# A coupled scan with six small operations of each step on GpSimd

### What is the reference?

```python
def _derivative(q, p, drive, coupling, bias):
    i_couple = jnp.tanh(q) @ coupling.T
    dq = q - q ** 3 / 3.0 - p + drive + i_couple + bias
    dp = EPSILON * (q + ALPHA - BETA * p)
    return (dq, dp)

def _rk4_step(q, p, drive, coupling, bias):
    dq1, dp1 = _derivative(q, p, drive, coupling, bias)
    dq2, dp2 = _derivative(q + 0.5 * DT * dq1, p + 0.5 * DT * dp1, drive, coupling, bias)
    dq3, dp3 = _derivative(q + 0.5 * DT * dq2, p + 0.5 * DT * dp2, drive, coupling, bias)
    dq4, dp4 = _derivative(q + DT * dq3, p + DT * dp3, drive, coupling, bias)
    q_next = q + DT / 6.0 * (dq1 + 2 * dq2 + 2 * dq3 + dq4)
    p_next = p + DT / 6.0 * (dp1 + 2 * dp2 + 2 * dp3 + dp4)
    return (clip(q_next), clip(p_next))

x = x + attention(scan(_rk4_step, cond, cond, x))
x = x + experts(gru(cond, x))
```

### Which lines change?

Six VectorE operations of each step leave VectorE and are done by GpSimd as eight: the difference of the two tanh (`left`), its sum of pairs (`left2`) and the weighted sum (`rest16`, now two adds); the sum `R` of stage 2; and the sums of the states `S1` and `S2` (`S2` now two adds). VectorE's multiply-adds by 2 become adds, `R` of stage 2 as the `R` of stage 0 plus the drive. Three new semaphores hand values over; the waits on the values that GpSimd makes are in stage 2 and stage 3.

```diff
     m.U = sb("U", [P, 4, 3, S8])
     m.T16, m.T32 = two("T16_", [P, 4, S8], F16), two("T32_", [P, 4, S8])
     m.left, m.left2, m.rest16 = sb("left", [P, 4, S8]), sb("left2", [P, 2, S8]), sb("rest16", [P, S8], BF16)
+    m.left3, m.S12 = sb("left3", [P, S8]), sb("S12", [P, 2, S8])
     m.R = sb("R", [P, 2, 2, S8])
     m.t1 = sb("t1", [P, 2, S8])
     m.t2, m.W, m.Y, m.NX, m.S1, m.S2, m.S3 = (sb(f"pair_{n}", [P, 2, S8]) for n in range(7))
@@ -208,6 +209,7 @@
         sem(n) for n in ("qk_mm", "v_mm", "s_mm", "pt_mm", "av_mm", "avt_mm", "out_mm", "gi_mm"))
     q_sb, k_sb, v_sb, exp_sb, pt_sb, av_sb, at_sb, gi_sb = (
         sem(n) for n in ("q_sb", "k_sb", "v_sb", "exp_sb", "pt_sb", "av_sb", "at_sb", "gi_sb"))
+    r0_ready, left_ready, sums = sem("r0_ready"), sem("left_ready"), sem("sums")
     nmax_ready, rsum_ready, x2_ready = sem("nmax_ready"), sem("rsum_ready"), sem("x2_ready")
     v_in = [sem(f"v_in{i}") for i in range(2)]
     wo_loaded = [sem(f"wo_loaded{i}") for i in range(2)]
@@ -476,6 +478,35 @@
                 attention(k)
                 gru_inputs(k)
 
+        @block.gpsimd
+        def _(pool):
+            tt = nc.gpsimd.tensor_tensor
+            for u in range(T + 1):
+
+                pool.wait_ge(t32_ready, u + 1)
+                tt(m.left[:], m.T32[(u + 1) % 2][:], m.T16[(u + 1) % 2][:], ALU.subtract).then_inc(left_ready, 1)
+                pool.wait_ge(left_ready, 3 * u + 1)
+                tt(m.left2[:], m.left[:, 0:2, :], m.left[:, 2:4, :], ALU.add).then_inc(left_ready, 1)
+                pool.wait_ge(left_ready, 3 * u + 2)
+                tt(m.left3[:], m.left2[:, 1, :], m.left2[:, 0, :], ALU.add).then_inc(left_ready, 1)
+                pool.wait_ge(left_ready, 3 * u + 3)
+                if u:
+                    pool.wait_ge(rest_done, u)
+                tt(m.rest16[:], m.left3[:], m.left2[:, 1, :], ALU.add).then_inc(rest_ready, 1)
+                if u == T:
+                    continue
+                par, i = ring(u)
+
+                pool.wait_ge(r0_ready, u + 1)
+                tt(m.R[:, 1, :, :], m.R[:, 0, :, :], m.drive_a[par][:, i, :, :], ALU.add).then_inc(sums, 1)
+                pool.wait_ge(v_ready, 4 * u + 2)
+                tt(m.S1[:], m.U[:, 1, 0:3:2, :], m.Z[par][:, i, :, :], ALU.subtract).then_inc(sums, 1)
+                pool.wait_ge(sums, 4 * u + 2)
+                pool.wait_ge(v_ready, 4 * u + 3)
+                tt(m.S12[:], m.S1[:], m.U[:, 2, 0:3:2, :], ALU.add).then_inc(sums, 1)
+                pool.wait_ge(sums, 4 * u + 3)
+                tt(m.S2[:], m.S12[:], m.U[:, 2, 0:3:2, :], ALU.add).then_inc(sums, 1)
+
         @block.vector
         def _(dve):
             vec = nc.vector
@@ -592,44 +623,31 @@
                     if zc:
                         after(zc)
                     t1 = square(z)
-                    r = step(tt(m.R[:, 0, :, :], da, zp, ALU.add))
+                    tt(m.R[:, 0, :, :], da, zp, ALU.add).then_inc(r0_ready, 1)
                 if before:
                     fma(hidden(m, u - LAG), pair(m.a2), -0.5, pair(m.a1h)).then_inc(h_full, 1)
                 if fhn:
                     t2 = cubic(z, t1)
-                    after(r)
+                    dve.wait_ge(r0_ready, u + 1)
                     w = step(fma(m.W[:], both(p), -DT / 2 * PSCALE, m.R[:, 0, :, :]))
                 if before:
                     dve.wait_ge(h_full, u - LAG)
                     tt(pair(m.h_lo), hidden(m, u - LAG), pair(m.h_hi), ALU.subtract).then_inc(h_lo_ready, 1)
-                left = 0
-                if fhn or u == T:
-                    dve.wait_ge(t32_ready, u + 1)
-                    left = step(tt(m.left[:], m.T32[(u + 1) % 2][:], m.T16[(u + 1) % 2][:], ALU.subtract))
                 if fhn:
                     after(t2, w)
                     base = step(fma(U[:, 1, 1:3, :], m.t2[:], DT / 2, m.W[:]))
-                return left, base if fhn else 0, r if fhn else 0
-
-            def stage1(u, v, left, r):
+                return base if fhn else 0
+
+            def stage1(u, v):
                 fhn, gru = u < T, v is not None
                 par, i = ring(u)
-                base = s1 = 0
-                if fhn or u == T:
-                    after(left)
-                    pairs = step(tt(m.left2[:], m.left[:, 0:2, :], m.left[:, 2:4, :], ALU.add))
+                base = 0
                 if fhn:
                     Us = U[:, 1, 0:3:2, :]
                     dve.wait_ge(v_ready, 4 * u + 2)
                     t1 = square(Us[:, 0, :])
-                    after(r)
                     w = step(fma(m.W[:], both(Us[:, 1, :]), -DT / 2 * PSCALE, m.R[:, 0, :, :]))
                     t2 = cubic(Us[:, 0, :], t1)
-                    s1 = step(tt(m.S1[:], Us, m.Z[par][:, i, :, :], ALU.subtract))
-                if fhn or u == T:
-                    after(pairs)
-                    fma(m.rest16[:], m.left2[:, 1, :], 2.0, m.left2[:, 0, :]).then_inc(rest_ready, 1)
-                if fhn:
                     after(t2, w)
                     base = step(fma(U[:, 2, 1:3, :], m.t2[:], DT / 2, m.W[:]))
                 if gru:
@@ -638,22 +656,19 @@
                         dve.wait_ge(gi_sb, 6 * (v // TW) + 4)
                     tt(m.gpre[:, 0:2, :].rearrange("p g n -> p (g n)"), rz[:, 0:2 * S8], m.gi[v // TW % 2][:, v % TW, 0:2 * S8], ALU.add
                        ).then_inc(gate_pre, 1)
-                return base, s1
-
-            def stage2(u, v, s1):
+                return base
+
+            def stage2(u, v):
                 fhn, gru = u < T, v is not None
                 par, i = ring(u)
-                base = s2 = late = 0
+                base = late = 0
                 if fhn:
                     Us = U[:, 2, 0:3:2, :]
-                    r = step(fma(m.R[:, 1, :, :], m.drive_a[par][:, i, :, :], 2.0, m.Z[par][:, i, :, :]))
                     dve.wait_ge(v_ready, 4 * u + 3)
                     t1 = square(Us[:, 0, :])
-                    after(r)
+                    dve.wait_ge(sums, 4 * u + 1)
                     w = step(fma(m.W[:], both(Us[:, 1, :]), -DT * PSCALE, m.R[:, 1, :, :]))
                     t2 = cubic(Us[:, 0, :], t1)
-                    after(s1)
-                    s2 = step(fma(m.S2[:], Us, 2.0, m.S1[:]))
                     after(t2, w)
                     base = step(fma(U[:, 3, 1:3, :], m.t2[:], DT, m.W[:]))
                 if fhn or u == T:
@@ -663,15 +678,16 @@
                     dve.wait_ge(n_done, v + 1)
                     dve.wait_ge(gate_act, 2 * v + 1)
                     step(stt(out=m.rn[:], in0=m.gate[:, 0, :], scalar=1.0, in1=nb[:, 0:S8], op0=ALU.add, op1=ALU.mult))
-                return base, s2, late, count[0]
-
-            def stage3(u, v, s2, late, rn):
+                return base, late, count[0]
+
+            def stage3(u, v, late, rn):
                 fhn, gru = u < T, v is not None
                 par, i = ring(u)
                 base = 0
                 if fhn:
                     Us = U[:, 3, 0:3:2, :]
-                    after(s2, late)
+                    after(late)
+                    dve.wait_ge(sums, 4 * u + 4)
                     s3 = step(fma(m.S3[:], m.S2[:], THIRD, m.late[par][:, i, :, :]))
                 if gru:
                     after(rn)
@@ -700,22 +716,22 @@
             dve.sem_inc(t32_ready, 1)
             for u in range(T + LAG + 1):
                 v = gru_step(u)
-                left, base, r = stage0(u, v)
+                base = stage0(u, v)
                 attention(4 * u)
                 if u < T:
                     after(base)
                     argument(U[:, 1, 0, :], DT / 2, U[:, 1, 1, :], 4 * u)
-                base, s1 = stage1(u, v, left, r)
+                base = stage1(u, v)
                 attention(4 * u + 1)
                 if u < T:
                     after(base)
                     argument(U[:, 2, 0, :], DT / 2, U[:, 2, 1, :], 4 * u + 1)
-                base, s2, late, rn = stage2(u, v, s1)
+                base, late, rn = stage2(u, v)
                 attention(4 * u + 2)
                 if u < T:
                     after(base)
                     argument(U[:, 3, 0, :], DT, U[:, 3, 1, :], 4 * u + 2)
-                base = stage3(u, v, s2, late, rn)
+                base = stage3(u, v, late, rn)
                 attention(4 * u + 3)
                 if u < T:
                     after(base)
```

### Where does the old version spend its time?

One profiled execution on the slowest core, in us unless ns is written; L12 is line 12 of the kernel. 1 busy time (PEld: TensorE's weight loads), 2 busy tenths in 40 slices (PEclk: granted clock), 3 DMA queues, 4 the chain that ended last, 5 costly groups with the idle time before them and its releaser, 6 DMA issues. The chain is left out here.

```text
span 1596.1 us, 63596 instructions
## 1 busy us (share of the span) xinstructions
PE 1280.2 (80%) x22048; PEld 1030.0 (65%) x22048; DVE 1189.6 (75%) x10830; ACT 743.9 (47%) x4108; POOL 64.8 (4%) x77
## 2 busy tenths in 40 slices
PE   2335888899999999999999999999878646798860
PEld 1224666677787777778777777877767644355540
DVE  7999777799999999998998999898333443523323
ACT  2333444465665666656565665665444323112320
POOL 0000000000000000000000000000000000430016
PEclk9999999999999999999999999999999755899985
DMA  5000122222222222222222222222222002116854
GB/s 202 1 2 22 56 71 62 61 68 72 77 78 77 70 70 78 77 72 68 75 66 67 73 77 66 75 71 70 80 86 68 7 2 87 53 60 201 249 173 119
DMA packets 86361, 124.10 MB, mean 78 GB/s; under 512 B 16608, under 2 KB 59424, under 8 KB 85408
## 3 DMA queue, kind: packets, MB, share of 16 engines
q1 hardware_dynamic: 82976, 111.74, 23.4%
q0 software_dynamic: 3072, 8.39, 1.7%
HBM read 98.05 MB, written 13.63 MB: 70 GB/s over the span
## 5 line engine op out<-in xcount | busy, mean ns | idle before, releaser
L462 ACT ACTIVATE T<-U 128x8 f16<-128x8 f32 x1024 | 214.3, 209 | 416.3 <-DVE U L495 401.2
L255 PE MATMUL bank<-T,C_hi 128*128 128x4 f16 x4096 | 263.5, 169 | 163.0 <-ACT T L462 148.2
L255 PEld LDWEIGHTS bank<-T,C_hi 128*128 128x128 f16 x4096 | 192.8, 101 | 271.0 <-ACT T L462 232.6
L267 PE MATMUL bank<-h_hi,Whh_lo 128*128 128x64 f16 (+1 forms) x3072 | 254.2, 190 | 45.9 <-DVE h_hi L495 45.7
L267 PE MATMUL bank<-h_hi,Whh_hi 128*128 128x64 f16 (+1 forms) x3072 | 254.2, 190 | 0.0
L267 PEld LDWEIGHTS bank<-h_hi,Whh_lo 128*128 128x128 bf16 x3072 | 203.9, 98 | 53.1 <-DVE h_hi L495 52.6
L267 PEld LDWEIGHTS bank<-h_hi,Whh_hi 128*128 128x128 f16 x3072 | 206.9, 99 | 0.4
L463 ACT ACTIVATE T<-U 128x8 f32<-128x8 f32 x1024 | 197.3, 193 | 0.0
L267 PE MATMUL bank<-h_lo,Whh_hi 128*128 128x64 bf16 (+1 forms) x3072 | 174.4, 189 | 0.0
L495 DVE SCALAR_TENSOR_TENSOR U<-bank,U 128x8 f32<-128x8 f32 x768 | 124.7, 162 | 23.4 <-PE bank L255 14.2
L507 DVE SCALAR_TENSOR_TENSOR pair<-t,U 128x16 f32<-128x16 f32 x768 | 134.2, 175 | 0.1
(11 more groups left out here) (192 smaller groups left out, 3054.2 us busy)
## 6 DMA issues: line engine op xcount, KB each, us to landing
wbuf<-in_wqkv SPq DMA_DIRECT2D x128, 384.0 KB, 3.5
wo<-in_wo SPq DMA_DIRECT2D x128, 128.0 KB, 2.2
wgu<-in_wgu SPq DMA_DIRECT2D x32, 352.0 KB, 4.5
V<-vrow SPq DMA_DIRECT2D x512, 16.0 KB, 2.4
wdn<-in_wdn SPq DMA_DIRECT2D x32, 176.0 KB
x_exchange<-V SPq DMA_DIRECT2D x4, 1024.0 KB, 13.8
xe<-x_exchange SPq DMA_DIRECT2D x32, 128.0 KB, 2.6
y_exchange<-y SPq DMA_DIRECT2D x32, 128.0 KB, 4.5
```

The costliest lines, as they stand in the source:

```text
L255: last = mm(bank[:, B * mo:B * mo + B], w[:, k, P * mo:P * mo + P], x[:, B * k:B * k + B], start=(start and mo == 0 and k == 0), stop=(sto ...
L267: last = mm(copies[:, :, at + B * mo:at + B * mo + B], w[:, k, D * g + P * mo:D * g + P * mo + P], x[:, B * k:B * k + B].unsqueeze(1).broa ...
L462: f(m.T16[u % 2][:, SLOT[s], :], m.U[:, s, 0, :], ACT.Tanh).then_inc(t16_ready, 1)
```

### How long did it take before?

| | before |
|---|---|
| median of 3 runs | 1594.84 us |
| the profiled execution | 1598.21 us, its span 1596.1 us |
| TensorE (PE) busy | 1280.2 us, 80% |
| VectorE (DVE) busy | 1189.6 us, 75%, 10830 instructions |
| ScalarE (ACT) busy | 743.9 us, 47% |
| GpSimd (POOL) busy | 64.8 us, 4%, 77 instructions |
| VectorE busy from 360 to 1180 us (both recurrences run) | 728.4 us of 820 |

### Did it help?

Run time stayed within half a per cent, down by 0.3%.

The changed kernel took 1592.87 us (median of 20 runs, 1588.63 to 1597.46), the kernel before 1598.03 us (20 runs, 1594.01 to 1601.29). The ratio is 0.997 with a 95% interval of 0.9961 to 0.998: faster by 0.3%, some 5 us. The forecast was 1630 us, slower; the measured time lies inside its wide range (1568 to 1720), but on the other side of the kernel before, so that being in the range says nothing for the mechanism.

A forecast was written before the change was run, and what follows sets the result against it. VectorE's chain of dependent operations was taken to set the loop's pace. 1594.84 us - 26 (slots) + 26 (late sum) + 35 (SBUF contention) gave about 1630 us, range 1568 to 1720; slower 0.62, faster 0.30, same 0.08.

The forecast's parts named there:

- 26 us of gain: VectorE's loop: the slots of `left` and the weighted sum save up to 0.14 us a step for about 185 steps.
- 26 us for a sum that comes late: Stage 3: `S2`, two GpSimd adds of 0.4 us, is taken up 0.1 us or more late in 256 steps.
- 35 us for two engines that read SBUF at once: Each step: three of eight GpSimd operations hold up VectorE's chain by 0.07 us, 54 us, most of it counted.
- VectorE is bound by its chain: VectorE's loop: dependent operations, not their number, set the time; several of the six stand in waits and give nothing.
- The rival named in advance: GpSimd's adds take 0.3 us, `S2` is in time, slots are pure gain: about 1568 us; faster overall got 0.30.

### Why was the prediction wrong?

The main cause of the measured 5 us: the six operations were worth only 15 us on VectorE, and GpSimd costs about 10 of them. With the six left out, and nothing put on GpSimd, the kernel took 1585.37 us, 0.9908 of the kernel before on the same chip (1600.71 us); the changed kernel stands at 0.997. The forecast added 26 us of gain, 26 us for a sum that comes late and 35 us for two engines that read SBUF at once; the runs show about 15, 5 and 4.

- **VectorE is bound by its chain, and several of the six stand in places where it waits anyway: right, but not everywhere.** With the six gone, stage 2, from which two of them left, did not get shorter at all (0.854 to 0.860 us). The gaps stay because each operation of the chain starts 0.03 to 0.04 us behind the end of the one it needs: square to cube 0.20 us, cube to base 0.21, whether something stands between them or not. But stage 3 is ended by TensorE's product in about half of steps 72 to 255 (in 49% of them VectorE stands idle for over 0.06 us before it adds the product, in the kernel before and in the changed one).
- **The slots of `left` (0.11 us) and of the weighted sum (0.05) give up to 0.14 us a step, 26 us in all, and the other four nothing: right in kind, too large.** With all six gone stage 0 was 0.05 us shorter and stage 1 0.03, 15 us in all. `left` stood 0.11 us in front of the base of stage 0, but without it the base waits for the operations before it, whose results it reads; a slot is worth only the part of it that no other dependence fills. The 0.03 us of stage 1 come once: they came when the weighted sum left alone, when `S1` left alone, and when both did.
- **GpSimd needs 0.4 us for each of two dependent adds, so that the sum of states comes 0.1 us late: right in kind, too large.** From one add to the next it was 0.30 us, 0.22 and 0.08 of hand-over. But before the first stand 0.14 us from VectorE's result to GpSimd's start, the second takes 0.26 us (0.22 is what other adds of its size take), and 0.10 pass until VectorE takes the sum up, 0.80 us in all where 0.76 were free. The sum was 0.05 us late in stage 3 (first operation 0.13 us behind the product's, 0.08 before). Where TensorE's product ends stage 3, part of that costs nothing: stage 3 grew by 0.041 us in the mean, and by 0.081 in the first steps, which have no attention. With stage 3 reading a state of VectorE's own instead of that sum, and all GpSimd operations still done, the kernel took 1589.71 us (0.9929) and stage 3 fell by 0.028 us. I charged 26 us for it; it is about 5.
- **Both engines read SBUF at once, and three of eight GpSimd operations hold up the chain by one slot, 54 us, of which 35 counted: this is the step that failed most.** It cost about 4 us in the changed kernel: that is what is left between 1589.71 us with the sum's delay taken away and 1585.37 with no GpSimd (0.018 us a step in the traces, 3 us; the intervals of the two times overlap, so that the size is known only roughly). Nor does contention alone turn the sign: with 4 in place of 35 and the other two terms as forecast the sum is still 4 us of loss, and it takes the late sum at 5 in place of 26 as well to make it a gain. That the engines do disturb each other is shown by itself. Eight GpSimd operations a step that nobody waits for, added to the kernel before, made it 13 us slower (ratio 1.009, 1.0062 to 1.0117). They stretch single VectorE operations, from 0.16 to 0.18 us, from 0.17 to 0.21 or from 0.16 to 0.25, and 0.042 of the 0.071 us a step came in stage 0, where `left` still stood close behind the stretched one. In the changed kernel `left` is gone from there, stage 0 is within 0.007 us of the kernel with no GpSimd, and the stretch falls into a gap of the chain. The Trainium skill, SBUF — State Buffer, "Who interferes with whom", says that a VectorE instruction with two SBUF inputs contends with a GpSimd instruction that reads SBUF, and calls the pair of ports that they share "an exclusive lock". The traces agree that they disturb each other, nearly always where VectorE's operation has two SBUF inputs. They do not show one engine held until the other is done: VectorE's operation is 0.02 to 0.09 us longer beside one of GpSimd's of 0.22 to 0.29 us, and one that starts 0.09 us or more behind a GpSimd operation of 0.22 us is not longer at all.
- **The rival named in advance, adds of 0.3 us and nobody held up, 1568 us, did not come either.** Its 0.3 us from one add to the next were right; the sum was late even so, for the way there and back. Its gain was taken from the same oversized slots.

The halves of the change differ in sign. With the late correction alone on GpSimd the kernel took 1588.02 us (0.9922 of the kernel before), with the sums of states alone 1603.47 us (1.0027, beside 1600.17 for the kernel before on that chip). The correction is written 1.55 us or more before TensorE's product reads it, and its two costly slots leave VectorE; the sums win 0.03 us in stage 1, and pay for it with the late hand-over in stage 3 (0.028 us) and in stage 0 (0.022 us), where the GRU's operation `h_lo` is stretched beside GpSimd's `R`. The two halves' ratios add up to 0.9949, against 0.997 and 0.9959 measured for the whole, which agrees within their intervals.

### What carries over to other kernels?

An operation that stands where an in-order engine waits for its own result costs nothing there (stage 2 here); before moving it, subtract from its slot the wait that stays without it. Give a second engine the work whose result is needed late (here 1.55 us after it is written), and leave on the first what is needed as soon as the second can make it (here 0.76 us for a way of 0.80); count the way to the helper and back, and not only its own operations. The price of a helper that reads SBUF beside VectorE can be measured alone, by giving it the same operations on tiles that nobody needs. Here that gave 13 us, nearly all there was to win, and it is an upper figure: once the moved operations had left VectorE, the gaps they left took up most of the stretch, and about 4 us remained, and the longer second add in front of the late sum.

### What did the runs show of the hardware that was not expected?

GpSimd's time for a small add depends little on its size: with the late correction alone on GpSimd 217 ns for 8 numbers a partition, 219 for 16 and 247 for 32; in the changed kernel 215, 224 and 274, with 0.08 us between one and the next that needs it. The Trainium skill, GPSIMD Engine Reference, "Elementwise — side-by-side cycle accounting", gives 2.6 cycles for a number of a two-input operation, which at its 1.2 GHz is an estimate of 35 ns for 16 numbers more; the trace shows 28 ns with the late correction alone on GpSimd (219 to 247) and 50 ns in the changed kernel (224 to 274), where VectorE starts an operation with two SBUF inputs 0.01 us behind the add of 32.

The disturbance goes both ways. Adds of 16 numbers on GpSimd take 0.22 us, but `R` and the second add of `S2`, which start within 0.02 us of a VectorE operation with two SBUF inputs, 0.25 to 0.26 (medians of steps 72 to 255). These 0.03 to 0.04 us are most of the 0.05 us by which `S2` comes late. Where VectorE's operation starts 0.04 us behind GpSimd's, GpSimd's keeps its 0.22 us, and VectorE's is the longer one.

VectorE's stretch is short and depends on when it starts: 0.04 us behind a GpSimd operation of 0.22 us it is 0.04 us, beside one of 32 numbers up to 0.09, and 0.09 us or more behind one of 0.22 us nothing. The GRU's `h_lo`, which starts 0.10 us behind the longer `R` of 0.25 us, still takes 0.183 us in place of 0.158. Operations with one input in PSUM were not stretched: `late<-bank,drive`, 0.09 us behind the second add of `S2`, takes 0.16 us as before. One input in SBUF does not always save an operation: with the late correction alone on GpSimd, `Z<-pair`, which reads one tile and has a median of 0.161 us, took 0.20 to 0.21 us in 20 of the steps 72 to 255, in all of which it started 0.02 to 0.03 us behind the add that makes `rest16`:

```profile
712.94 0.20 POOL L495 TENSOR_TENSOR rest<-left 128x8 bf16<-128x8 f32 x1
712.97 0.21 DVE L599 TENSOR_SCALAR Z<-pair 128x8 f32<-128x8 f32 x1
```
